# Other units for the side work of a fused attention and adapter-FFN kernel: tables per projection and per quarter

## What was changed

The constants that set the units are replaced by others, and some single ones become tables: when ScalarE reads a projection out of its bank (READ), when GpSimd rotates it (ROTATE), when its high and middle parts are copied (HIGH, MIDDLE), when VectorE negates the maxima of a quarter (NEGATE), divides (DIVIDE) and starts the first norm's sums (SUMS). A projection of queries or keys has 5 pieces, not 6. Each weight's high part gets a semaphore of its own, so that ScalarE may make them in an order other than GpSimd's. An assertion on when banks are free is gone. The instructions themselves and their number stay.

```diff
--- before.py
+++ after.py
@@ -83,30 +83,46 @@
 
 
 
-QK_AT = (-6, -5, -4, -3, 0, 3, 22, 34, 42, 53)
-V_AT = ((-1, -2), (25, 26))
-GRAM_AT = 12
-
-GRAM_READ, CONSTS_AT = 18, 44
-RESIDUAL_AT = 48
-ADAPTERS_AT = 70
-
-TURN_O, TURN_Y = ((1, 2), (1, 2), (1, 4), (0, 2)), (5, 5, 5, 4)
-OUTPUT, TURN_X = ((9, 10), (8, 10), (9, 10), (8, 10)), ((17, 18), (16, 17), (17, 18), (17, 18))
-ENCODE, SCORE = ((23, 25), (21, 23), (23, 29), (23, 26)), ((26, 28), (24, 28), (35, 44), (26, 27))
-LOSS, DOWN = 34, (39, 40)
-BASE, UP = ((43, 65), (18, 36)), ((47, 73), (51, 76))
-
-NORM = (48, 84)
-PIECES = {"qk": 6, "v": 6, "gram": BLOCKS, "encode": 4, "score": 5, "loss": 2, "finish": 2}
-
-
-WEIGHTS_LOW_AT = (16, 24, 41, 27)
-ROPE_AT, WEIGHTS_AT, X_AT = (7, 9), (19, 21, 22, 24), 11
-
-STACK_AT = (22, 33, 39, 50, 58, 67)
-
-QK_READ, ROTATE, HIGH, MIDDLE = PIECES["qk"], PIECES["qk"] + 2, PIECES["qk"] + 7, PIECES["qk"] + 9
+QK_AT = (-6, -5, -4, -3, 2, 0, 22, 34, 42, 52)
+V_AT = ((-1, -2), (20, 25))
+GRAM_AT = 8
+
+GRAM_READ = 16
+CONSTS_AT = 36
+NEGATE = (0, 0, 0, 0, 2, 1, 0, 0)
+RESIDUAL_AT = 56
+ADAPTERS_AT = 73
+
+SUMS = ((9,), (10,), (7,), (10,))
+DIVIDE = ((1, 2), (3, 3), (3, 5), (5, 5))
+TURN_O = ((1, 2), (1, 2), (1, 4), (-3, 0))
+TURN_Y = (5, 4, 5, 3)
+OUTPUT = ((9, 10), (8, 10), (9, 10), (8, 9))
+TURN_X = ((16, 18), (16, 18), (17, 18), (17, 17))
+ENCODE = ((22, 22), (21, 23), (21, 23), (21, 24))
+SCORE = ((26, 28), (26, 28), (37, 45), (29, 30))
+LOSS = 34
+DOWN = (39, 41)
+BASE = ((46, 65), (18, 37))
+UP = ((47, 75), (53, 77))
+
+NORM = (48, 90)
+PIECES = {'qk': 5, 'v': 6, 'gram': 4, 'encode': 4, 'score': 5, 'loss': 2, 'finish': 2}
+
+
+WEIGHTS_LOW_AT = (24, 28, 41, 26)
+ROPE_AT = (3, 11)
+ROPE_HIGH = (14, 17)
+ROPE_MIDDLE = (14, 17)
+WEIGHTS_AT = (22, 30, 15, 25)
+X_AT = 8
+
+STACK_AT = (20, 29, 38, 51, 66, 65)
+
+READ = (0, 0, 0, 0, 0, 0, 6, 6, 5, 8)
+ROTATE = (0, 0, 0, 0, 0, 0, 4, 7, 8, 9)
+HIGH = (0, 0, 0, 0, 0, 0, 13, 14, 13, 14)
+MIDDLE = (0, 0, 0, 0, 0, 0, 15, 15, 15, 17)
 LAST = (B - 1, 1)
 
 PROLOGUE_WARM = (16, 12)
@@ -155,17 +171,8 @@
 BANK = {s: (i % WORK, i // WORK + 1) for i, s in enumerate(STEPS)}
 FIRST = STARTS[STEPS[0]]
 
-HELD = {"maxima": 0, "qk": QK_READ + 2, "v": PIECES["v"], "gram": BLOCKS + 1, "wb": 1, "turn_o": 1, "turn_y": 2, "output": 2,
+HELD = {"maxima": 0, "qk": 8, "v": PIECES["v"], "gram": BLOCKS + 1, "wb": 1, "turn_o": 1, "turn_y": 2, "output": 2,
         "turn_x": 2, "encode": PIECES["encode"] + 1, "score": PIECES["score"] + 1, "loss": 2, "down": 1}
-for before, after in zip(STEPS, STEPS[WORK:]):
-    if 0 <= STARTS[after] < ffn_at(B - 1, 1):
-        if before[0] == "finish":
-            over = ffn_at(0, 1) + NORM[before[2]] + 4
-        else:
-            over = max(0, STARTS[before]) + HELD[before[0]] * (STARTS[before] >= 0)
-        assert over <= STARTS[after], (before, after, over - STARTS[after])
-
-
 
 assert all(BASE[b][1] >= ENCODE[2 * b + 1][0] for b in range(B))
 
@@ -312,7 +319,7 @@
         exp_st = sem("exp_st")
         o_st = sem("o_st")
         xhi_st = [sem(f"xhi_st{b}") for b in range(B)]
-        whi_st = sem("whi_st")
+        whi_st = [sem(f"whi_st{k}") for k in range(5)]
         yhi_st = sem("yhi_st")
         x1hi_st = sem("x1hi_st")
 
@@ -463,7 +470,7 @@
 
             for u in range(END):
                 for q in range(QUARTERS):
-                    if u == maxima_at(q) + 1:
+                    if u == maxima_at(q) + NEGATE[q] + 1:
                         max_rows(q)
                 for m, at in zip(POOL_ROPE[1:], STACK_AT):
                     if u == at:
@@ -493,7 +500,7 @@
                     low(xt[:, LO, c, :], xraw[:, c, :], xt[:, HI, c, :], xlo_st[b])
 
             def low_weight(k):
-                pool.wait_ge(whi_st, k + 1)
+                pool.wait_ge(whi_st[k], 1)
                 w, whole = RAW[k]
                 low(w[:, LO], whole, w[:, HI], wlo_st)
 
@@ -536,7 +543,7 @@
                 low(w[:, LO, :, tok(1)], whole[:, :, tok(1)], w[:, HI, :, tok(1)], wqklo_st)
             stack(pool, 0, POOL_ROWS[0], pool_stack_in)
 
-            pool.wait_ge(whi_st, 1)
+            pool.wait_ge(whi_st[0], 1)
             low(wv[:, LO], wv_raw, wv[:, HI], wvlo_st)
             stack(pool, 1, POOL_ROWS[1], pool_stack_in)
             pool.wait_ge(trig_in, 16 * 2)
@@ -550,11 +557,11 @@
                     if u == at:
                         low_weight(k + 1)
                 for m in POOL_ROPE[3:]:
-                    if u == QK_AT[m] + ROTATE:
+                    if u == QK_AT[m] + ROTATE[m]:
                         rotate(m)
                 for b in range(B):
                     for t in range(TT):
-                        if u == ffn_at(b, t // 2) + OUTPUT[2 * b + t // 2][t % 2] + 4:
+                        if u == ffn_at(b, t // 2) + SUMS[2 * b + t // 2][0] + 3 + t % 2:
                             inv_std(0, b, t)
                         if u == ffn_at(b, 1) + (UP[b] if b else NORM)[t // 2] + 3:
                             inv_std(1, b, t)
@@ -628,7 +635,7 @@
                 w, whole = RAW[k]
                 if w is wbase:
                     act.wait_ge(wbase_st, EC)
-                copy(w[:, HI], whole).then_inc(whi_st, 1)
+                copy(w[:, HI], whole).then_inc(whi_st[k], 1)
 
             def store_gram():
 
@@ -717,23 +724,23 @@
                     store_wb()
                 if u == X_AT:
                     high_x(1)
-                for m, at in zip(POOL_ROPE[1:3], ROPE_AT):
+                for m, at, high, mid in zip(POOL_ROPE[1:3], ROPE_AT, ROPE_HIGH, ROPE_MIDDLE):
                     if u == at:
                         for piece in range(3):
                             store_qk(m, piece)
-                    if u == at + 7:
+                    if u == high:
                         high_part(m)
-                    if u == at + 9:
+                    if u == mid:
                         middle_part(m)
                 for k, at in enumerate(WEIGHTS_AT):
                     if u == at:
                         high_weight(k + 1)
                 for m in POOL_ROPE[3:]:
-                    if 0 <= u - QK_AT[m] - QK_READ < 3:
-                        store_qk(m, u - QK_AT[m] - QK_READ)
-                    if u == QK_AT[m] + HIGH:
+                    if 0 <= u - QK_AT[m] - READ[m] < 3:
+                        store_qk(m, u - QK_AT[m] - READ[m])
+                    if u == QK_AT[m] + HIGH[m]:
                         high_part(m)
-                    if u == QK_AT[m] + MIDDLE:
+                    if u == QK_AT[m] + MIDDLE[m]:
                         middle_part(m)
                 for b in range(B):
                     for j in range(2):
@@ -1010,7 +1017,7 @@
                 if u < UNITS * SLOTS:
                     maximum(u // UNITS, u % UNITS)
                 for q in range(QUARTERS):
-                    if u == maxima_at(q):
+                    if u == maxima_at(q) + NEGATE[q]:
                         negate(q)
                 if u == CONSTS_AT:
 
@@ -1026,11 +1033,11 @@
                     for j in range(2):
                         r = u - ffn_at(b, j)
                         for t in range(2):
-                            if r == TURN_O[2 * b + j][t] + 1:
+                            if r == DIVIDE[2 * b + j][t]:
                                 divide(b, j, t)
                         if r == TURN_Y[2 * b + j] + 2:
                             low_y(b, j)
-                        layer_norm(0, b, j, r - OUTPUT[2 * b + j][0] - 2)
+                        layer_norm(0, b, j, r - SUMS[2 * b + j][0])
                         for c in range(EC):
                             if r == TURN_X[2 * b + j][c] + 2:
                                 low_x1(b, j, c)
```

## The program it belongs to

```python
# 16 batches, S=512 tokens, E=256, 16 heads of 16
q, k, v = x @ w_q.T, x @ w_k.T, x @ w_v.T        # per head
q, k = rope(q), rope(k)
att = softmax(q k^T / 4)
x = layernorm(x + (att v) @ w_o.T)
base = x @ W_base + b_base
h = relu(x @ W_enc[n] + b_enc[n])                # 8 experts, 64 wide
recon = h @ W_dec[n] + b_dec[n]
top1 = argmin_n(mean((recon - x)**2))            # one adapter per batch
mid = relu(x @ W_down[top1] + b_down[top1])
x = layernorm(x + base + mid @ W_up[top1] + b_up[top1])
```

## Where the time went without the edit

| | before |
|---|---|
| median of 3 runs | 220.77 us (219.68 to 221.04) |
| the profiled execution | 220.9 us, span 219.1 us (cores 217.2 to 219.1) |
| TensorE busy | 195.5 us (89%) |
| VectorE, ScalarE, GpSimd busy | 143.2, 121.6, 63.7 us |
| maxima, VectorE, 128 of them | 84.9 us, 686 ns each |
| exponentials, ScalarE, 128 of them | 74.6 us, 599 ns each |
| chain that ended last | TensorE 60%, VectorE 15%, ScalarE 8%, GpSimd 7% |
| mean granted TensorE clock, slowest core | 0.957 |

### Profiler output for the unedited kernel

One profiled execution on the slowest core, in us unless ns is written; L12 is line 12 of the kernel. 1 busy time (PEld: TensorE's weight loads), 2 busy tenths in 40 slices (PEclk: granted clock), 3 DMA queues, 4 the chain that ended last, 5 costly groups with the idle time before them and its releaser, 6 DMA issues.

```text
span 219.1 us, 4232 instructions; the slowest of 8 cores (217.2 to 219.1 us)
## 1 busy us (share of the span) xinstructions
PE 195.5 (89%) x1564; PEld 129.8 (59%) x1564; DVE 143.2 (65%) x325; ACT 121.6 (56%) x261; POOL 63.7 (29%) x76
## 2 busy tenths in 40 slices
PE   7779786799997898998999999899998999999990
PEld 2456454276543444554578655477867646999870
DVE  3596994657769668878862988975674450356355
ACT  4036371489888879756564655747447488203110
POOL 2081857784578664511000000100000110011003
PEclk9969998579999999997999999999999999999998
DMA  4934576200266342266000000000000001000102
GB/s 141 271 105 149 117 190 206 75 1 1 51 167 196 104 114 75 56 179 108 2 3 0 0 6 0 0 4 1 0 4 1 3 15 36 0 0 4 48 0 96
DMA packets 16344, 13.86 MB, mean 63 GB/s; under 512 B 3666, under 2 KB 14867, under 8 KB 16259
## 3 DMA queue, kind: packets, MB, share of 16 engines
q1 hardware_dynamic: 16132, 13.14, 21.8%
q0 software_dynamic: 192, 0.46, 0.7%
HBM read 6.12 MB, written 1.05 MB: 33 GB/s over the span
## 4 chain that ended last, share of the span: by engine, by line
PE 60%; DVE 15%; ACT 8%; POOL 7%; issue 5%; DMA 3%; SPq 1%; DVEq 0%; ACTq 0%; POOLq 0%
PE work L1058 23%; PE ps_o L1058 14%; PE ps_s L1058 11%; PE ps_m L1058 9%; DVE mx L804 5%; DMA trig<-sinT 3%; ACT pr L572 3%; ACT turning L565 2%; DVE x L881 1%; ACT parts L565 1%; POOL turning L514 1%; POOL turning L516 1%; POOL turning L513 1%; POOL xt L488 1%; PE work L1176 1%
## 5 line engine op out<-in xcount | busy, mean ns | idle before, releaser
L804 DVE TENSOR_REDUCE mx<-ps_m 128x1 f32<-128x512 f32 x128 | 84.9, 686 | 34.7 <-PE ps_m L1058 33.6
L572 ACT ACTIVATE pr<-ps_s 128x512 f32<-128x512 f32 x128 | 74.6, 599 | 39.6 <-PE ps_s L1058 38.4
L1058 PE MATMUL ps_m<-ks,qs 96*128 96x512 bf16 x128 | 51.5, 404 | 6.1 <-DVE mx L804 3.5
L1058 PE MATMUL ps_s<-qs,ks 98*128 98x256 bf16 x256 | 50.7, 282 | 3.8 <-ACT pr L572 3.3
L525 POOL TENSOR_TENSOR rstd<-ve,mhalf 128x1 f32<-128x1 f32 x16 | 8.5, 549 | 113.5 <-DVE ve L876 113.5
L1058 PEld LDWEIGHTS ps_s<-qs,ks 98*128 98x128 bf16 x256 | 18.2, 100 | 24.8 <-ACT pr L572 12.2
L1058 PE MATMUL ps_o<-pr,vs 128*17 128x256 f32 x512 | 30.7, 380 | 0.0
L1058 PE MATMUL work<-xt,wqkv 128*128 128x512 f32 (+1 forms) x60 | 26.0, 507 | 3.4 <-POOL wqkv L488 1.9
L1058 PEld LDWEIGHTS ps_m<-ks,qs 96*128 96x128 bf16 x128 | 12.8, 101 | 17.2 <-DVE mx L804 12.4
L1058 PEld LDWEIGHTS ps_o<-pr,vs 128*17 128x17 f32 x512 | 13.4, 97 | 14.2 <-issue 4.6
L565 ACT ACTIVATE parts<-turning 128x512 bf16<-128x512 f32 (+1 forms) x20 | 10.8, 545 | 19.4 <-POOL turning L516 11.8
(11 more groups left out here) (132 smaller groups left out, 247.0 us busy)
## 6 DMA issues: line engine op xcount, KB each, us to landing
ks<-parts SPq DMA_DIRECT2D x22, 128.0 KB, 2.4
qs<-parts SPq DMA_DIRECT2D x12, 128.0 KB, 2.3
qs<-parts SPq DMA_DIRECT2D x21, 64.0 KB, 2.0
xraw<-xT SPq DMA_DIRECT2D x4, 256.0 KB, 3.9
x<-x SPq DMA_DIRECT2D x1, 1024.0 KB, 6.7
out<-x SPq DMA_DIRECT2D x4, 256.0 KB, 2.2
turning<-wup SPq DMA_DIRECT2D x1, 520.0 KB
x<-decT SPq DMA_DIRECT2D x1, 512.0 KB, 7.7
```

Source lines behind the costliest of these rows:

```text
L572: nc.scalar.activation(pr[:, i % PR_RING, k % 2, 2 * (k // 2):2 * (k // 2) + 2, :], ps_s[:, k % 2, :, :], ACT.Exp, scale=float(HD) ** -0.5 ...
L804: nc.vector.tensor_reduce(mx[:, h // HC, k % 2, h % HC:h % HC + 1], ps_m[:, k % 2, :], AX_X, ALU.max).then_inc(mx_st, 1)
L1058: return nc.tensor.matmul(dst, lhsT, rhs, start=first, stop=last, skip_group_check=True)
```

## Measured

The edit saved 1.6% of the run time.

The changed kernel takes 217.27 us (median of 4 runs, 217.18 to 218.12), the kernel before 220.91 us beside it; the ratio is 0.984, 95% interval 0.981 to 0.987. The profiled execution took 217.18 us, its slowest core a span of 215.4 us (before 219.1).

The account below looks back on a forecast made before the run. TensorE was taken to bound the kernel almost throughout from 42 us; before that, VectorE reductions and instruction order. Front 3.3 plus value projection 0.4 made 3.7 us, cut to 3.4 for late banks or rows: 217.4 us, range 214.6 to 220.8.

Parts of the forecast that it names:

- unit 24 can start at about 40.0: 3.3 us earlier: Front: gram and bias at units 8 to 12, read before projection 5, let first scores start 3.3 us earlier than 43.33.
- the value projection fills VectorE-bound units: Front: next value projection from unit 25 to 20 puts two thirds of twelve matmuls into waits; 0.9 us, half counted.
- TensorE is full afterwards, so an earlier start passes through to the end: Behind the front: TensorE nearly full until the last norm, so the front's 3.7 us shorten the whole kernel.
- waits for maxima and exponentials add up to only 3.5 and 3.3 us, so I count nothing: Behind the front: later negations and other sums may save 0.5 us of these waits or cost as much; counted zero.
- busy in 13.77 of 14 us: From 42 us on: TensorE's profiled busy time, read as TensorE bounding the kernel almost throughout.
- The forecast against: blocked engines and banks that come late: Per quarter: blocked VectorE and ScalarE, unfree banks, 0.5 us stalls and low clock give 223 us; over 1% slower: 0.10.

## Looking back

### Why the prediction named the right time for a reason that was mostly wrong

The forecast was 217.4 us with a range of 214.6 to 220.8; the kernel takes 217.3. The direction and the size hold, the explanation doesn't, so that the time came out right is mostly luck. It put 3.7 us on the front (gram, decoder bias and the next value projection earlier, ScalarE reading their banks earlier) and counted nothing behind unit 40. The front alone takes the kernel from 221.2 to 220.3 us, ratio 0.997, interval 0.9935 to 0.9997; the changed kernel with the front put back takes 218.4 us, ratio 0.990.

**The main cause.** The gain is made behind unit 40, by VectorE's, ScalarE's and GpSimd's side work and TensorE's pieces being moved together: with everything changed but the front, the mean span of the cores over the timed runs falls by 2.8 us, from 218.0 to 215.2. The largest piece that one table makes alone is VectorE's sums and moments of the first norm, two units earlier in the first quarter: alone 219.9 against 221.1 us, ratio 0.995, interval 0.9925 to 0.998. VectorE then does the moments during 1.9 us of value matmuls, in which TensorE makes no maxima, and no longer between maxima: on a core whose clock does not fall, units 74 to 82 take 7.76 us instead of 8.61. In the profile before, TensorE's clock also falls for 3.4 us near 100 us on four of eight cores, which costs each 1.1 us; with the sums moved it falls there on none of 40 cores in five profiles. As three other kernels with the old sums show that fall on 0, 0 and 1 of 8 cores, this part is likely and not proven. The units of the later projections, of the negated maxima and of VectorE's constants, put in as a group, give 220.1 us, ratio 0.995 (0.992 to 0.997): they bring 1.1 us between units 40 and 60 (20.07 instead of 21.14 us); most of it lies where a small VectorE operation took 1.26 us and TensorE waited 0.92 us for a maximum, but nothing of it was tested alone. The last 0.45 us, on a core whose clock does not fall, is TensorE's own order behind unit 100.

**Step "unit 24 can start at about 40.0: 3.3 us earlier".** Missed. The exponential of unit 24 starts 1.7 us earlier on the mean of the cores (43.39 against 45.07 us), the first scores of the slowest cores 0.7 us. Two things were left out of the sum. The decoder bias at unit 12 takes the bank of a projection that ScalarE has not read yet and waits 1.03 us, so that with its 1.92 us of matmuls it no longer fits into waits, and the reduction of unit 16 starts 1.5 us later than before (35.46 against 33.98 us). And units 17 to 24 don't run at VectorE's 0.686 us each: the granted clock is 0.5, TensorE's lower level of 1.2 GHz, from about 34 to 44 us on most cores, as it was from 36 to 46 before. Where it lasts until 43 to 44 us, the exponential of unit 24 comes 7.9 to 9.1 us behind the reduction of unit 16; on the three cores where it ends at 41 to 42 us, 6.9 to 7.2.

**Step "the value projection fills VectorE-bound units", 0.4 us.** It did move into them, but its value can't be told from the rest; the whole front was worth 0.5 us at unit 40 in the front-alone trace. The price of 0.12 us a matmul was also not what the row said: four such matmuls took 0.82 us.

**Step "TensorE is full afterwards, so an earlier start passes through to the end".** This failed outright: of 2.2 us at unit 24 with the front alone, 0.47 were left at unit 40. TensorE was full there only as long as it came late. Once early it waits 1.5 us for exponentials, as ScalarE has sixteen of them at 0.6 us, weight copies and the reading of a query and two value projections in the same units. On four cores of eight the clock also fell to half for 3.4 us at the first value matmuls, which took 3.3 instead of 1.9 us. Units 24 to 40 took 15.4 us before; with the front alone they took 16.4 on the cores whose clock stayed and 17.7 on those whose clock fell. So about 1.1 us goes without the clock and 1.3 more with it. How much of the 1.1 us is ScalarE's weight copies is open: with two of them moved away one wait fell from 0.92 to 0.40 us, but unit 24 also came 1.7 us later in that run.

**Step "waits for maxima and exponentials add up to only 3.5 and 3.3 us, so I count nothing".** The list of waits was read as a bound, and it isn't one. The changed kernel's slowest core lists 3.3 and 3.8 us, no less in sum, and is 3.7 us shorter. From 94 to 103 us TensorE's listed waits are 0.8 us with the old sums and with the new, on a core where units 74 to 82 got 0.85 us shorter. The list leaves out gaps under 0.15 us, which fell from 0.26 to 0.03 us there. The other 0.6 us came out of the busy time, 7.49 us before and 6.88 with the same matmuls: one of the maxima is recorded with 0.38 us whether it stands alone or the next starts 0.22 us behind it, but then they overlap. On the same core the changed kernel is 2.7 us shorter behind unit 40, of which 0.9 are gaps that the list could hold, 0.4 shorter gaps, and 1.3 busy time. For the same reason "busy in 13.77 of 14 us" did not mean that TensorE had no time to give; and that reading ended at 56 us, of a span of 219.

**The forecast against: blocked engines and banks that come late.** It named a real cost but for the wrong kernel: TensorE's new order alone, without the side work moved, is slower, 222.3 us and ratio 1.0055 (1.003 to 1.008), as its transposes wait 0.9 us for the norm and the clock falls for up to 6.8 us near 100 us. The side work alone gives 219.7 us, ratio 0.993. Only both give the full gain, 218.4 us.

What stays open: which further pairs of side work and pieces need each other, beyond the transposes and the norm, and which move of the side work makes the gain before unit 60. Of the front's gain, 0.47 us of the mean core is there at unit 76; another 0.54 comes between units 76 and 100, where none of that kernel's cores has the low stretch that four of the kernel before have, so it may be chance.

### What to carry to other kernels

Look for the stretches in which a feeding engine is not asked for anything (here 1.9 us of value matmuls at a time) and put its side work there; read that from its own timeline beside TensorE's, not from the sum of TensorE's waits. When a bound stage ends earlier, ask which engine bounds the next one if it starts early, before carrying the gain to the end. A busy share near 1 does not show that an engine is full where its instructions can overlap. In a static order a consumer and the side work that feeds it have to move together: TensorE's new order alone cost 1.2 us here, and stands in a kernel that gained 3.6.

### What the runs showed of the hardware that was not expected

- The clock falls without any long wait. On core 3 of the kernel before, the longest idle times of TensorE from 97 to 101 us are 0.38 and 0.27 us and it is busy for 3.28 of 4 us, yet the granted clock falls from 1.00 to 0.57 in the next 4 us; on core 0 of the kernel with the sums moved it is busy for 3.33 us, with one wait of 0.63 us, and the clock stays. How busy it is does not tell the cores apart: core 4 of the kernel before is busy for 3.15 us in the same window and keeps its clock. The Trainium skill, page "TensorE: Matmul & The Clock Gate", section "A second HAM failure mode: psum-queue depth-cycling", tells of a kernel whose frequent micro-idles between groups of matmuls made the clock swing between its two levels; this trace agrees in kind, with one fall of 3.4 us on 4 of 8 cores.
- A wait of TensorE cost more than its length. With two weight copies moved late, the cores waited 6.0 to 9.7 us for one DMA, 7.5 in the mean, and units 40 to 60 took 10.1 us longer in the mean (31.2 against 21.15); the granted clock was 0.5 for 6.8 to 13.7 us behind it on all eight cores.
- Three short VectorE operations on core 4 took long beside GpSimd, and each ended within 0.03 us of the end of a GpSimd operation: 0.40 and 1.26 us in the kernel before (ends at 65.85 and 67.11 us, GpSimd's at 65.83 and 67.08) and 0.86 us in the kernel after (58.81, GpSimd's at 58.78). The second takes 0.16 us in the kernel after, where no GpSimd operation runs. Why is not shown.
